# The last stage of a four-stage network on one core in a new order: the third batch quantised beside the last scores, the last batch normalised by ScalarE, the last pair worked tile by tile on two engines

## The chip, the cores and the metric

The kernel runs on one core of a Trainium2 chip. A core has five engines with queues of their own, which meet only by semaphores: TensorE (PE, with its weight loads as PEld), VectorE (DVE), ScalarE (ACT), GpSimd (POOL) and SyncE (SP), which here issues the DMA transfers. Every engine works through its own instructions in the order in which they are written: an instruction that waits holds up everything behind it on that engine. PE reads SBUF and writes PSUM (eight banks), POOL can't read PSUM. The metric is the device time of one execution in microseconds (us).

## The reference

The input is four batches of 512 tokens with 128 features. Four residual blocks follow one another: causal attention with 16 heads, a layer of 8 experts of which each token uses 2, causal attention with 16 query heads and one key head, and a gated feed-forward layer in FP4. Only the last two matter here. The last one:

```python
def fp4_quant_dequant(x):            # in blocks of 16 along the features
    scale = max(max(|block|) / 6.0, 1e-12)
    q = nearest of 0, 0.5, 1, 1.5, 2, 3, 4, 6 to |x / scale|
    return q * sign(x) * scale
def fp4_linear(x, w):
    return fp4_quant_dequant(x) @ fp4_quant_dequant(w).T
gate, up = fp4_linear(x, w_gate), fp4_linear(x, w_up)      # 352 features each
return fp4_linear(silu(gate) * up, w_down)                 # back to 128 features
x = x + ffn(layernorm(x))
```

## The kernel before

The tokens of a batch are four tiles of 128, so the last stage has 16 tiles, 0 to 15, and 8 pairs of tiles, 0 to 7. All four batches stay in SBUF in `x`. The whole network is one list of named steps (`network_order`); each engine goes through the list and issues its own part of each step, so the list fixes the order on every engine. Semaphores carry the dependences.

The second attention (stage A1) works through rounds of four head groups. `S` are scores of queries against keys (their maxima, line 828, on DVE), `ST` are the turned scores: PE writes them into two banks in turn, ACT makes powers of them (line 715), PE multiplies with the values (`PV`, line 632), ACT copies the result (line 756), PE turns it (`OT`, line 670), DVE normalises it into `on_all` (`OT`, lines 847 and 848). Behind the fourth group come `ONT` (turn), `WO` (output weights) and on DVE the sum into `x` (line 856). I write OT3.0 for group 0 of batch 3.

The last stage (stage F) has these steps:

- `LN`: DVE takes mean and variance of four tiles (lines 1135, 1138), POOL makes `rstd` of them (1151, 1152).
- `NORM`: DVE normalises four tiles into `xn` (1145), four instructions.
- `QX`: the FP4 quantisation of a batch: DVE finds block scales and powers of two (seven instructions, 963 to 980), POOL rounds with an addition, a subtraction and a multiplication (985, 986, 990).
- `XT`: PE turns `xn` (1517) into the shared bank `misc`, ACT copies it out (1572).
- `GU`: PE multiplies a tile with the gate and up weights (1535), ACT makes silu (1581), or tanh while the attention still needs the exponential (tiles under `LONE` = 6, 1579). `HH`: DVE multiplies gate and up (1618; two instructions for tiles under 6, 1615 and 1616).
- `QH`: the FP4 quantisation of a pair of tiles, six instructions on DVE (1631 to 1635, 979, 980) and three on POOL (985, 986, 990).
- `HT`: PE turns a quantised tile (1548), ACT copies it (1589, 1590). `DN`: PE multiplies a pair with the down weights and adds `x` by a multiplication with the identity (1558, 1560). `DA`: ACT writes the pair to `x` (1594).

The order around these steps is made by `fp4_order`. From tile 6 on the pattern of a pair m is: GU of pair m+1, QH of m, HH of m+1, DA of m-2, HT and DN of m-1. The part up to tile 6 is merged into the last attention rounds by `merged`, which spreads the shorter of two lists evenly over the longer. The shared bank `misc` is handed on by `take`: the next step of PE that writes it first waits until the last one's reader is done:

```python
        def take(s, value):

            if free[0]:
                pe.wait_ge(*free[0])
            free[0] = (s, value)
```

Behind the last step of a batch SP stores that batch of `x` with one transfer (line 1696).

Of the kernel before, what the change touches and what calls it, by code (L numbers as in the profile page):

```python
# [189 lines left out]
def fp4_order():  # L190


    pairs = NB // 2

    def hidden(m):
        b, t = m // pairs, 2 * (m % pairs)
        if 2 * m < LONE:
            return [("GU", b, t, 0), ("HH", b, t, 0), ("GU", b, t + 1, 0), ("HH", b, t + 1, 0)], []
        return [("GU", b, t, 0), ("GU", b, t + 1, 0)], [("HH", b, t, 0), ("HH", b, t + 1, 0)]

    def rest(m):
# [4 lines left out]
    for m in range(B * pairs):
        b, k = m // pairs, m % pairs
        if k == pairs - 1 and b + 1 < B:
            o.append(("XT", b + 1, 0, 0))
            if b and b + 2 < B:  # L210
                o.append(("LN", b + 2, 0, 0))
        if m == LONE // 2 - 1:
            o.append(("DA", 0, 0, 0))
        made, read = hidden(m + 1) if m + 1 < B * pairs else ([], [])
        if k == 0 and b < 2:
            o += [(n, b + 1, 0, 0) for n in ("NORM", "QX")]
# [759 lines left out]

# [837 lines left out]
```

## Time and profile before

| | |
|---|---|
| median of 3 runs | 690.12 us (689.91 to 692.48) |
| the profiled execution, its own time | 691.6 us |
| its span, first to last instruction | 689.8 us |
| busy over the span: PE, DVE, ACT, POOL | 577.1, 467.0, 338.9, 222.2 us |
| mean granted TensorE clock | 0.964 of full speed |

The span is what the trace shows; 1.8 us of the profiled execution's time lie around it. An engine's share of the whole span is an average over four different stages, so the last stage (from some 583 us on) is read by itself.

### The profile page before, as it was taken

Reading aid. Unit: us, or ns where it says so; the run is one execution under the profiler, and the core shown is the slowest. Engines: PE = TensorE matmul, PEld = TensorE weight load, DVE = VectorE, ACT = ScalarE, POOL = GpSimd, SP = SyncE. Lnnn points to the kernel's source line nnn. Section 1 sums busy time; section 2 is a strip of 40 time slices with the busy share of each in tenths; the row PEclk is TensorE's granted clock in tenths of the full one; section 3 lists DMA queues with packets and bytes.
Section 4 is the critical chain, followed back from the end, with each engine's and each line's share of the span. In section 5 each row is a group of like instructions: output and inputs, shape, how many; then the busy total and the mean of one; then the engine's idle time right before and its main releaser. Section 6 shows DMA issues by size and latency. Waiting matters only on the chain.

```text
span 689.8 us, 12898 instructions
## 1 busy us (share of the span) xinstructions
PE 577.1 (84%) x4502; PEld 388.9 (56%) x4502; DVE 467.0 (68%) x1155; ACT 338.9 (49%) x654; POOL 222.2 (32%) x224
## 2 busy tenths in 40 slices
...
DMA packets 51294, 53.43 MB, mean 77 GB/s; under 512 B 6975, under 2 KB 44081, under 8 KB 51201
## 3 DMA queue, kind: packets, MB, share of 16 engines
...
## 4 chain that ended last, share of the span: by engine, by line
PE 38%; DVE 15%; POOL 4%; issue 3%; ACT 3%; DMA 1%; SPq 1%; POOLq 0%; DVEq 0%; ACTq 0%
PE ps L632 5%; PE ps L1251 5%; DVE mx L828 4%; PE ps L613 4%; PE ps L589 4%; PE ps L1239 2%; PE ps L1535 2%; PE ps L658 2%; PE ps L1230 1%; PE ps L592 1%; ACT pT L715 1%; DVE xn L1145 1%; PE ps L616 1%; PE ps L1232 1%; PE ps L1231 1%
## 5 line engine op out<-in xcount | busy, mean ns | idle before, releaser
L828 DVE TENSOR_REDUCE mx<-ps 128x2 f32<-128x1024 f32 (+2 forms) x192 | 196.1, 1041 | 65.7 <-PE ps L592 64.8
L715 ACT ACTIVATE pT<-ps 128x512 f32<-128x512 f32 x320 | 182.9, 596 | 53.2 <-PE ps L616 49.7
L592 PE MATMUL ps<-mask_qk,identb 128*128 128x128 bf16 (+2 forms) x352 | 87.5, 249 | 0.0
L616 PE MATMUL ps<-mask_kq,identb 128*128 128x128 bf16 (+1 forms) x320 | 81.5, 255 | 0.0
L632 PE MATMUL ps<-pT,vA 128*32 128x512 f32 (+3 forms) x1024 | 77.0, 435 | 1.4 <-ACT pT L715 1.4
L613 PE MATMUL ps<-stB,kA 128*128 128x512 bf16 (+3 forms) x256 | 61.6, 307 | 11.3 <-ACT pT L715 10.7
L613 PE MATMUL ps<-stB 128*128 128x512 bf16 (+3 forms) x256 | 61.4, 306 | 5.7 <-ACT pT L715 4.3
L589 PE MATMUL ps<-kA,stA 128*128 128x512 bf16 (+3 forms) x256 | 57.6, 307 | 9.5 <-DVE mx L828 8.4
L589 PE MATMUL ps<-stA 128*128 128x512 bf16 (+3 forms) x256 | 58.1, 309 | 7.9 <-DVE mx L828 4.2
L632 PEld LDWEIGHTS ps<-pT,vA 128*32 128x32 f32 x1024 | 40.1, 110 | 31.3 <-issue 20.1
L1275 ACT ACTIVATE pT<-ps 128x512 f32<-128x512 f32 x46 | 27.4, 595 | 61.2 <-PE ps L1233 61.2
L1251 PE MATMUL ps<-w_sb,pT 128*128 x368 | 49.5, 278 | 0.8 <-ACT pT L1285 0.8
L1251 PEld LDWEIGHTS ps<-w_sb,pT 128*128 128x128 f32 x368 | 45.4, 194 | 1.9 <-issue 1.8
L756 ACT ACTIVATE oT<-ps 128x512 f32<-128x512 f32 x32 | 19.1, 597 | 48.6 <-PE ps L632 48.6
L613 PEld LDWEIGHTS ps<-stB,kA 128*128 128x128 bf16 x256 | 21.6, 100 | 37.3 <-ACT pT L715 25.1
L589 PEld LDWEIGHTS ps<-stA 128*128 128x128 bf16 x256 | 24.1, 100 | 28.2 <-issue 11.8
L589 PEld LDWEIGHTS ps<-kA,stA 128*128 128x128 bf16 x256 | 23.7, 100 | 26.8 <-DVE mx L828 10.2
L616 PEld LDWEIGHTS ps<-mask_kq,identb 128*128 128x128 bf16 x320 | 31.7, 99 | 11.1 <-issue 1.6
L613 PEld LDWEIGHTS ps<-stB 128*128 128x128 bf16 x256 | 22.2, 99 | 27.4 <-ACT pT L715 14.9
L592 PEld LDWEIGHTS ps<-mask_qk,identb 128*128 128x128 bf16 x352 | 35.3, 100 | 2.3 <-issue 0.6
L722 ACT ACTIVATE mrow<-ps 12x512 bf16<-12x512 f32 x32 | 18.6, 580 | 28.5 <-PE ps L640 28.2
L869 POOL TENSOR_TENSOR part<-q,part 128x512 bf16<-128x512 f32 x8 | 9.2, 1162 | 61.6 <-ACT part L746 61.6
...
## 6 DMA issues: line engine op xcount, KB each, us to landing
...
```

The lines of the kernel that those rows point to most:

```text
L589: pe.matmul(ps[:, bank, at:at + w], stA[:, 0, h, qb * P:w], kk[:, 0:w], start=(at == 0), stop=False)
L592: last = pe.matmul(diagonal, identb[:], mask_qk[:].unsqueeze(1).broadcast_to([P, per, P]), start=False, stop=True)
L613: last = pe.matmul(bank[:, at:at + w], kk[:, kb * P:(kb + 1) * P], stB[:, 0, h, kb * P:T], start=(at == 0), stop=False)
L616: last = pe.matmul(blocks, identb[:], mask_kq[:].unsqueeze(1).broadcast_to(blocks.shape), start=False, stop=True)
L632: last = pe.matmul(ps[VW * j:VW * (j + 1), O_BANK, kb * P:T], vA[:, kb, g * HG + j if layer == 0 else 0, :], pT[:, g % 2, j, off:off + w], ...
L658: pe.matmul(misc[0:m, :], w[:], xnT[:], start=True, stop=True).then_inc(a[name.lower()], 1)
L715: act.activation(dst_, src, ACT.Exp, scale=SCALE).then_inc(a["ex"], 1)
L722: act.activation(mrow[32 * (g % 2):32 * (g % 2) + 3 * HG, :], misc[0:3 * HG, :], ACT.Copy).then_inc(a["negm"], 1)
L756: act.activation(oT[:], ps[:, O_BANK, :], ACT.Copy).then_inc(a["oTs"], 1)
L828: nc.vector.tensor_reduce(mx[:, g % 2, qb, heads[0]:heads[0] + nh], src, AX.X, ALU.max).then_inc(a["maxd"], 1)
L1251: pe.matmul(o, hT[:, n % 2, c * P:(c + 1) * P], w2e[:, bass.ds(tiles[n] + c * D, D)], start=(c == 0), stop=False)
L1275: act.activation(h_sb[:, n % 2, :], ps[:, S_BANK[1] + n % 2, :], ACT.Gelu).then_inc(M["ge"], 1)
```

## The change

`fp4_order` is written out by hand and gives three lists: one is merged into the attention's last rounds up to WO of batch 2, the second into the rest of them, the third follows. Third batch (batch 2): LN, NORM and QX now stand in the second list, as do QH of pair 2 and HT and DN of pairs 0 and 1. From tile 6 on, HT and DN of pair m-1 stand ahead of GU of pair m+1. NORM of batch 3 is done by ACT, in two passes of four instructions: subtract the mean (`negm`, which POOL makes), multiply by `rstd`. The last pair is quantised tile by tile: QA (tile 14) on DVE and POOL, QB (tile 15) on DVE alone. `KEEP` is 16 matmuls of constants on PE, whose result nobody reads, between DN of pair 6 and HT of tile 14. The last batch is stored in two halves. Three PSUM banks are chosen by other limits.

```diff
-    o = [("XT", 0, 0, 0), ("LN", 1, 0, 0)] + hidden(0)[0]
-    for m in range(B * pairs):
-        b, k = m // pairs, m % pairs
-        if k == pairs - 1 and b + 1 < B:
...
-        o += made + [("QH", b, k, 0)]
-        o += read
-        if m > LONE // 2 - 1:
-            o.append(("DA", (m - 2) // pairs, (m - 2) % pairs, 0))
-        if m:
-            o += rest(m - 1)
...
+    def down(m):
+        return of("HT", 2 * m, 2 * m + 1) + pair("DN", m)
+
+    one = whole("XT", 0) + whole("LN", 1) + lone(0, 1) + whole("NORM", 1) + whole("QX", 1) + lone(2, 3) + pair("QH", 0)
+    one += whole("XT", 1) + lone(4)
+    two = lone(5) + whole("LN", 2) + pair("QH", 1) + down(0) + whole("NORM", 2) + pair("DA", 0) + pair("QH", 2) + whole("QX", 2)
+    two += down(1) + pair("DA", 1)
+    o = whole("LN", 3) + of("GU", 6, 7) + of("HH", 6, 7) + whole("XT", 2) + whole("NORM", 3) + down(2)
+    o += of("GU", 8, 9) + pair("QH", 3) + whole("QX", 3) + of("HH", 8, 9) + pair("DA", 2) + down(3)
+    o += of("GU", 10, 11) + pair("QH", 4) + of("HH", 10, 11) + pair("DA", 3) + whole("XT", 3) + down(4)
+    o += of("GU", 12, 13) + pair("QH", 5) + of("HH", 12, 13) + pair("DA", 4) + down(5)
+    o += of("GU", 14, 15) + pair("QH", 6) + of("HH", 14) + [("QA", 3, 1, 0)] + of("HH", 15) + [("QB", 3, 1, 0)]
+    o += pair("DA", 5) + down(6) + [("KEEP", 0, 0, 0)] + pair("DA", 6) + down(7) + pair("DA", 7)
+    return one, two, o
...
-    beside, rest = upto(of("F", fp4_order()), ("F", "GU", LONE // NB, LONE % NB, 0))
-    return o + merged(of("A1", steps1[B] + steps1[B + 1]), beside) + rest
+    added, ahead, rest = (of("F", steps) for steps in fp4_order())
+    turned = steps1[B] + steps1[B + 1]
+    third = turned.index(("WO", B - 2, 0, 0)) + 1
+    return o + merged(of("A1", turned[:third]), added) + merged(of("A1", turned[third:]), ahead) + rest
...
+        def block_powers(v, n, sc, top, inv, tmp):
+
+            n_, y = n // BLK, tmp[:, 0, 0:n]
+            blocks, eng = v.rearrange("p (k c) -> p k c", c=BLK), nc.vector
+            link(eng, eng.tensor_reduce(top, blocks, AX.X, ALU.max, apply_absolute_value=True))
+            link(eng, eng.scalar_tensor_tensor(sc, top, 1.0 / 6.0, fixed[:, 0:1].broadcast_to(sc.shape), ALU.mult, ALU.max))
+            link(eng, eng.reciprocal(inv, sc))
+            link(eng, eng.scalar_tensor_tensor(y.rearrange("p (k c) -> p k c", c=BLK), blocks, 1.0 - 2.0 ** -24,
+                                               inv.unsqueeze(2).broadcast_to([P, n_, BLK]), ALU.mult, ALU.mult))
...
+            elif name == "KEEP":
+
+                for s, value in ((R["hh"], NT - 1), (R["hb"], NT // 2)):
+                    pe.wait_ge(s, value)
+                    for _ in range(8):
+                        pe.matmul(ps[:, S_BANK[0], :], identb[:], identb[:].unsqueeze(1).broadcast_to([P, NB, P]), start=True, stop=True)
...
+            if name == "NORM" and b == B - 1:
+                act.wait_ge(N["rstd"], 3 * B + b + 1)
+                act.wait_ge(N["xt"], 3 * B + b)
+                for k in range(NB):
+                    ins = act.activation(xn[:, k, :], x[:, b * NB + k, :], ACT.Identity, bias=negm[:, k:k + 1])
+                ins.then_inc(setup["su_took"], 1)
+                act.wait_ge(setup["su_took"], 7)
+                for k in range(NB):
+                    ins = act.activation(xn[:, k, :], xn[:, k, :], ACT.Copy, scale=rstd[:, k:k + 1])
+                ins.then_inc(N["norm"], 1)
...
+            elif name in ("QA", "QB"):
+
+                m, k = b * 2 + t, "AB".index(name[1])
+                dve.wait_ge(R["hh"], 2 * m + k + 1)
+                dve.wait_ge(R["hq"], m - 1)
+                c, n_ = slice(k * I, (k + 1) * I), I // BLK
+                sc = qs[:, 1 + m % 2, 0, k * n_:(k + 1) * n_]
+                top, inv = (scales_at(m)[:, (2 * k + j) * n_:(2 * k + j + 1) * n_] for j in range(2))
+                tmp = tmp_h[:, m % 2, :, c]
+                block_powers(hh[:, m % 2, k, :], I, sc, top, inv, tmp)
+                if k == 0:
+                    powers_of_two(tmp[:, 0], tmp[:, 1]).then_inc(R["hb"], 1)
+                else:
+                    link(v, powers_of_two(tmp[:, 0], tmp[:, 1]))
+                    dve.wait_ge(R["ht"], 2 * m - 2)
+                    link(v, on_grid(v, I, tmp))
+                    scaled(v, I, hq[:, 2 * t + 1, :], sc, tmp).then_inc(R["hb"], 1)
...
+                if b == B - 1:
+                    pool.wait_ge(N["stat"], 3 * B + b + 1)
+                    nc.gpsimd.tensor_tensor(negm[:], fixed[:, 2:3].broadcast_to([P, NB]), mv[:, :, 0], ALU.subtract)
...
+            elif name == "QA":
+                m, tmp = 2 * b + t, tmp_h[:, 1, :, 0:I]
+                pool.wait_ge(R["hb"], m + 1)
+                pool.wait_ge(R["ht"], (b - 1) * NB + 2 * t + 2)
+                link(nc.gpsimd, on_grid(nc.gpsimd, I, tmp))
+                scaled(nc.gpsimd, I, hq[:, 2 * t, :], qs[:, 1 + m % 2, 0, 0:I // BLK], tmp).then_inc(R["hq"], 1)
...
-            for b in range(B):
+            for b in range(B - 1):
                 sp.wait_ge(R["done"], (b + 1) * (NB // 2))
                 sp.dma_start(ov[:, b], x[:, b * NB:(b + 1) * NB, :]).then_inc(out_done, 16)
-            sp.wait_ge(out_done, 16 * B)
+            for k in range(2):
+                sp.wait_ge(R["done"], (B - 1) * (NB // 2) + k + 1)
+                sp.dma_start(ov[:, B - 1, 2 * k:2 * k + 2], x[:, NT - NB + 2 * k:NT - NB + 2 * k + 2, :]).then_inc(out_done, 16)
+            sp.wait_ge(out_done, 16 * (B + 1))
```

Three places in the order of the engines follow. Rows name line, operation, and out<-in; lines of the new kernel are its own (977 to 980, 985, 986 are QH's six instructions there, 1640 and 1641 HH, 843 and 844 OT, 1151 NORM, 959 the first of QX, 1523 XT, 1541 GU, 1557 HT, 1573 and 1575 DN).

DVE, at the first quantised pair (pair 0) in the attention's last rounds; before:

```order
L1615 SCALAR_TENSOR_TENSOR w_sb<-w_sb,ps 128x352 [waits si_r]
L1616 SCALAR_TENSOR_TENSOR w_sb<-w_sb,ps 128x352 [waits dve_seq]
L847 RECIPROCAL rec<-ps 128x16 [waits ont_1,ot_1]
L848 TENSOR_TENSOR on_all<-ps,rec 128x4x32 [waits dve_seq]
L1631 TENSOR_REDUCE ps<-w_sb 128x44 [waits hh_r]
L1632 SCALAR_TENSOR_TENSOR qs<-ps,fixed 128x44 [waits dve_seq]
L1633 RECIPROCAL ps<-qs 128x44 [waits dve_seq]
L1635 SCALAR_TENSOR_TENSOR stA<-w_sb,ps 128x704 [waits dve_seq]
L979 TENSOR_SCALAR stA<-stA 128x704 [waits dve_seq]
L980 TENSOR_SCALAR stA<-stA 128x704 [waits dve_seq]
```

and now:

```order
L1640 SCALAR_TENSOR_TENSOR w_sb<-w_sb,ps 128x352 [waits si_r]
L1641 SCALAR_TENSOR_TENSOR w_sb<-w_sb,ps 128x352 [waits dve_seq]
L977 TENSOR_REDUCE ps<-w_sb 128x44 [waits hh_r]
L978 SCALAR_TENSOR_TENSOR qs<-ps,fixed 128x44 [waits dve_seq]
L979 RECIPROCAL ps<-qs 128x44 [waits dve_seq]
L980 SCALAR_TENSOR_TENSOR stA<-w_sb,ps 128x704 [waits dve_seq]
L985 TENSOR_SCALAR stA<-stA 128x704 [waits dve_seq]
L986 TENSOR_SCALAR stA<-stA 128x704 [waits dve_seq]
L843 RECIPROCAL rec<-ps 128x16 [waits ont_1,ot_1]
L844 TENSOR_TENSOR on_all<-ps,rec 128x4x32 [waits dve_seq]
```

QH of pair 0 has moved from behind OT3.0 to ahead of it.

DVE, at OT3.2, between QH of pair 1 and QX of batch 2; before, from OT3.2 on:

```order
L847 RECIPROCAL rec<-ps 128x16 [waits ot_1]
L848 TENSOR_TENSOR on_all<-ps,rec 128x4x32 [waits dve_seq]
L1145 SCALAR_TENSOR_TENSOR xn<-x,mv,rstd 128x128 [waits xt,rstd]
L1145 SCALAR_TENSOR_TENSOR xn<-x,mv,rstd 128x128 x3
L847 RECIPROCAL rec<-ps 128x16 [waits ot_1]
L848 TENSOR_TENSOR on_all<-ps,rec 128x4x32 [waits dve_seq]
L963 TENSOR_REDUCE qs<-xn 128x32 [waits xq_r,norm]
L966 SCALAR_TENSOR_TENSOR qs<-qs,fixed 128x32 [waits dve_seq]
```

and now, from the end of QH of pair 1 to OT3.2 and the first of QX:

```order
L986 TENSOR_SCALAR stA<-stA 128x704 [waits dve_seq]
L1151 SCALAR_TENSOR_TENSOR xn<-x,mv,rstd 128x128 [waits xt,rstd]
L1151 SCALAR_TENSOR_TENSOR xn<-x,mv,rstd 128x128 x3
L977 TENSOR_REDUCE ps<-w_sb 128x44 [waits hq_r,hh_r]
L978 SCALAR_TENSOR_TENSOR qs<-ps,fixed 128x44 [waits dve_seq]
L979 RECIPROCAL ps<-qs 128x44 [waits dve_seq]
L980 SCALAR_TENSOR_TENSOR stA<-w_sb,ps 128x704 [waits dve_seq]
L985 TENSOR_SCALAR stA<-stA 128x704 [waits dve_seq]
L986 TENSOR_SCALAR stA<-stA 128x704 [waits dve_seq]
L843 RECIPROCAL rec<-ps 128x16 [waits ot_1]
L844 TENSOR_TENSOR on_all<-ps,rec 128x4x32 [waits dve_seq]
L959 TENSOR_REDUCE qs<-xn 128x32 [waits xq_r,norm]
```

NORM of batch 2 has moved from behind OT3.2 to ahead of it, and QH of pair 2 from behind the sum into x to between the two.

PE, from XT of batch 3 on; before:

```order
L1517 MATMUL ps<-ident,xn 128x128 x4
L1535 MATMUL ps<-wguT,part 128x352 x4
L1548 MATMUL ps<-ident,w_sb 128x128 x2
L1548 MATMUL ps<-ident,w_sb 96x128
L1548 MATMUL ps<-ident,w_sb 128x128 x2
L1548 MATMUL ps<-ident,w_sb 96x128
L1558 MATMUL ps<-wdT,vraw 128x128 x3
L1560 MATMUL ps<-x,ident 128x128
```

and now:

```order
L1523 MATMUL ps<-ident,xn 128x128 x4
L1557 MATMUL ps<-ident,w_sb 128x128 x2
L1557 MATMUL ps<-ident,w_sb 96x128
L1557 MATMUL ps<-ident,w_sb 128x128 x2
L1557 MATMUL ps<-ident,w_sb 96x128
L1573 MATMUL ps<-wdT,vraw 128x128 x3
L1575 MATMUL ps<-x,ident 128x128
L1573 MATMUL ps<-wdT,vraw 128x128 x3
L1575 MATMUL ps<-x,ident 128x128
L1541 MATMUL ps<-wguT,part 128x352 x4
```

GU of tiles 12 and 13 stood directly behind XT and ahead of HT of tiles 8 and 9; it now stands behind HT of tiles 8 and 9 and behind DN of that pair.

## Rows read from the trace of the kernel before

**Rows 1.** Busy time by stage: window, its length, each engine, clock, DMA
```profile
640.00:650.00 10.00, 7.90 (x38) 5.29 (x38) 9.73 (x18) 3.23 (x10) 9.60 (x8) 1.00 0.09 26
```

**Rows 2.** DVE timeline, 603 to 621 us (start, duration, instruction, idle before)
```profile
603.69 0.26 DVE L847 RECIPROCAL rec<-ps 128x16 f32<-128x16 f32 x1 [0.41 <-PE ps L670]
...
604.19 0.88 DVE L1631 TENSOR_REDUCE ps<-w_sb 128x44 f32<-128x704 f32 x1
...
607.30 0.53 DVE L980 TENSOR_SCALAR stA<-stA 128x704 f32<-128x704 f32 x1
...
616.04 0.89 DVE L1631 TENSOR_REDUCE ps<-w_sb 128x44 f32<-128x704 f32 x1
...
620.50 0.38 DVE L1138 BATCH_NORM_AGGREGATE mv<-stats 128x2 f32<-128x6 f32 x4
```

**Rows 3.** PE timeline, 604 to 613 us
```profile
604.42 0.63 PE L1517 MATMUL ps<-ident,xn 128*128 128x128 f32 x4
...
612.03 1.45 PE L1535 MATMUL ps<-wguT,part 128*128 128x352 f32 x4 [1.17 <-DVE w_sb L1616]
```

**Rows 4.** Timeline of DVE and POOL, 640 to 651 us
```profile
640.85 0.86 DVE L1631 TENSOR_REDUCE ps<-w_sb 128x44 f32<-128x704 f32 x1
...
645.72 1.67 POOL L985 TENSOR_TENSOR stA<-stA 128x704 f32<-128x704 f32 x1
...
645.77 5.24 DVE L1145 SCALAR_TENSOR_TENSOR xn<-x,mv,rstd 128x128 f32<-128x128 f32 x4
...
649.21 1.38 POOL L990 TENSOR_TENSOR w_sb<-stA,qs 128x704 f32<-128x704 f32 x1
```

**Rows 5.** DVE timeline, 626 to 635 us
```profile
626.01 1.14 DVE L1145 SCALAR_TENSOR_TENSOR xn<-x,mv,rstd 128x128 f32<-128x128 f32 x4 [1.15 <-POOL rstd L1152]
...
630.93 0.68 DVE L963 TENSOR_REDUCE qs<-xn 128x32 f32<-128x512 f32 x1
...
634.00 0.68 DVE L856 TENSOR_TENSOR x<-ps,x 128x512 f32<-128x512 f32 x1
```

**Rows 6.** PE timeline, 626 to 629 us
```profile
626.65 2.36 PE L632 MATMUL ps<-pT,vA 128*32 128x512 f32 x32 [0.75 <-ACT pT L715]
```

**Rows 7.** All instructions of L836: shortest, median and longest in ns
```profile
L836 DVE TENSOR_TENSOR mpart<-fixed,mx x32: 143/176/1003, 39.3 to 582.4; 128x16 bf16<-128x16 f32 x32
```

**Rows 8.** Timeline of the last pairs, 662 to 688 us
```profile
662.21 1.59 POOL L990 TENSOR_TENSOR w_sb<-stA,qs 128x704 f32<-128x704 f32 x1
...
664.83 0.82 PE L1548 MATMUL ps<-ident,w_sb 128*128 128x128 f32 x6
...
666.34 0.91 PE L1558 MATMUL ps<-wdT,vraw 128*128 128x128 f32 x6 [0.70 <-ACT vraw L1590]
...
668.20 2.53 PE L1535 MATMUL ps<-wguT,part 128*128 128x352 f32 x8
...
671.27 0.52 DVE L1618 TENSOR_TENSOR w_sb<-ps,w_sb 128x352 f32<-128x352 f32 x1 [0.66 <-ACT w_sb L1581]
...
686.74 0.38 ACT L1594 ACTIVATE x<-ps 128x256 f32<-128x256 f32 x1 [3.87 <-PE ps L1560]
```

**Rows 9.** PE timeline, 658 to 665 us
```profile
658.25 1.12 PE L1517 MATMUL ps<-ident,xn 128*128 128x128 f32 x4 [4.30 <-POOL xn L990]
...
660.05 4.94 PE L1535 MATMUL ps<-wguT,part 128*128 128x352 f32 x8 [0.69 <-ACT part L1572]
```

**Rows 10.** PE in half microseconds: length, busy, granted clock, DMA
```profile
664.50:665.00 0.50, 0.50 (x4) 0.76 0.00 0
```

**Rows 11.** DVE groups by shape: busy us, mean ns, idle before
```profile
L986 DVE TENSOR_TENSOR pT<-pT 128x352 f32<-128x352 f32 x1 | 0.5, 526 | 0.0
```

**Rows 12.** PE timeline at 424 us, two matmuls of L621 in a row
```profile
424.52 0.59 PE L621 MATMUL ps<-identb 128*128 128x512 bf16 x2
```

**Rows 13.** ACT groups by shape, 560 to 690 us
```profile
L715 ACT ACTIVATE pT<-ps 128x512 f32<-128x512 f32 x63 | 35.8, 598 | 7.4 <-PE ps L616 6.4
...
L1589 ACT ACTIVATE vraw<-ps 128x256 f32<-128x256 f32 x16 | 6.2, 386 | 7.8 <-PE ps L1548 7.8
```

More of the change, by code:

```diff
@@ L190, in fp4_order @@
 def fp4_order():
[L193 to L201, printed above, removed]
-        b, k = m // pairs, m % pairs
-        return [("HT", b, 2 * k, 0), ("HT", b, 2 * k + 1, 0), ("DN", b, k, 0)]
-    o = [("XT", 0, 0, 0), ("LN", 1, 0, 0)] + hidden(0)[0]
@@ L206, in fp4_order @@
-    for m in range(B * pairs):
-        b, k = m // pairs, m % pairs
-        if k == pairs - 1 and b + 1 < B:
[L209 to L216, printed above, removed]
-        o += made + [("QH", b, k, 0)]
-        o += read
-        if m > LONE // 2 - 1:
-            o.append(("DA", (m - 2) // pairs, (m - 2) % pairs, 0))
-        if m:
-            o += rest(m - 1)
-        if k == pairs - 1 and b + 2 < B:
-            o += [(n, b + 2, 0, 0) for n in (("NORM", "QX") if b else ("LN",))]
@@ L225, in fp4_order, with of, lone, pair @@
-    m = B * pairs - 1
-    return o + rest(m) + [("DA", n // pairs, n % pairs, 0) for n in (m - 1, m)]
+    def of(name, *tiles):
+        return [(name, n // NB, n % NB, 0) for n in tiles]
+    def lone(*tiles):
+        return [step for n in tiles for step in of("GU", n) + of("HH", n)]
+    def pair(name, m):
+        return [(name, 2 * m // NB, m % (NB // 2), 0)]
+    def whole(name, b):
+        return [(name, b, 0, 0)]
+    def down(m):
+        return of("HT", 2 * m, 2 * m + 1) + pair("DN", m)
@@ L1497, in turn_bank @@
         def turn_bank(n):
-            return ps[:, O_BANK, :] if n % 2 and n > LONE - 4 else misc
+            return ps[:, O_BANK, :] if n % 2 and n >= LONE - 1 else misc
         def down_at(m):
-            if m < LONE // 2 - 2:
+            if m < LONE // 2 - 1:
                 return ps[:, S_BANK[1], 0:2 * P].rearrange("p (k c) -> p k c", k=2)
@@ L1507, in scales_at @@
         def scales_at(m):
-            return ps[:, S_BANK[1] + 1, m % 2 * 2 * P:(m % 2 + 1) * 2 * P] if m < 2 else ps[:, ST_BANK[1], m % 2 * 2 * P:(m % 2 + 1) * 2 * P]
+            return ps[:, S_BANK[1] + 1, m % 2 * 2 * P:(m % 2 + 1) * 2 * P] if 2 * m < LONE else ps[:, ST_BANK[1], m % 2 * 2 * P:(m % 2 + 1) * 2 * P]
         def fp4_tensor(pe, take, name, b, t, u):
@@ L1531, in fp4_tensor @@
                 if n == LONE + 1:
-                    pe.wait_ge(R["hb"], LONE // 2 - 1)
-                    pe.wait_ge(R["done"], LONE // 2 - 2)
+                    pe.wait_ge(R["hb"], LONE // 2)
+                    pe.wait_ge(R["done"], LONE // 2 - 1)
                 for c in range(2):
@@ L1598, in fp4_vector @@
             n = b * NB + t
-            if name in ("LN", "NORM"):
+            if name == "LN" or name == "NORM" and b < B - 1:
                 norm_vector(dve, 3 * B + b, name, b, (A[1]["xdone"], b + 1))
```

20 lines of the change are left out of this document (9 added, 11 removed).

## The prediction

> **What bounds it now.** I read the busy time by stage first. After the attention rounds, VectorE (DVE) is the busy engine: 9.73 of 10 us from 640 on, GpSimd (POOL) 9.60 beside it [rows 1]. Then the timeline, for who waits for whom, with names from the step list: batch b, tile n (0 to 15), pair m (0 to 7). QH of a pair is 3.65 us of DVE (604.19 to 607.83) [rows 2], then some 4.95 of POOL (1.67 + 1.67 + 1.39 and gaps, 645.72 to 650.59) [rows 4]. The end is a chain: POOL hands over pair 4 (QH4) at 663.80, HT8 starts at 664.83, the next GU at 668.20, the second HH of that pair ends at 671.79, QH7 and its POOL part follow, and the last DA starts at 686.74 [rows 8].
>
> One behaviour decides much. NORM3 took 5.24 us while POOL ran its three operations, NORM2 1.14 with POOL idle [rows 4, 5]: a DVE operation with two operands in SBUF waits until the running POOL operation ends.
>
> **The sum, against the profiled execution** (span 689.8, 691.6 with what lies around it; the median of the runs, 690.12, is 1.5 below that, so I add the difference in span to 690.1).
>
> *Place one, 603 to 608.* QH0 now stands ahead of OT3.0 on DVE. HH3 ended at 603.28 (603.69 less 0.41 idle) [rows 2], so QH0 runs 603.3 to 606.95 and OT3.0's two operations (604.19 - 603.69 = 0.5) end at 607.5. PE's next step in the shared bank, XT1, went at 604.42 [rows 3]; it now waits until 607.55, and the scores, GU4 and PV3.1 queue behind it: +3.1. Back comes HH4's place: it no longer waits behind WO2's addition, which cost PE 1.17 idle [rows 3]. LN2 (619.69 to 620.88, 1.2 [rows 2]) has moved ahead of OT3.1 and QH1. QH1, at 616.04 before [rows 2], I place at 618.9 (+3.1 - 1.2 + 1.0).
>
> *Place two, 619 to 635.* QH1 ends at 622.55 and NORM2 follows at once, just as POOL starts QH1's part. So NORM2 costs 5.24 as NORM3 did, not 1.14. QH2 (3.65) ends at 631.45, and only then does OT3.2 (0.5) run, which PE had ready some 3 us before. HT2 waits for it in the shared bank, with the last two scores and PV3.3 queued behind. HT2 (half of 0.82 [rows 8]), its copies (some 0.6) and two exponentials (0.6 each) [rows 13] later, PV3.3 starts at 634.25 against 626.65 [rows 6]: +7.6. From PV3.3 to the sum into x took 634.00 - 626.65 = 7.35; DN1 (668.20 - 666.34 = 1.86 [rows 8]) now stands in it, partly where PE waits for DVE: between 0 and 1.86, I take 1.0, less 0.3 for QX2, which the sum waited for. x of batch 3 ends at 643.0 against 634.68 [rows 5]: **+8.3**.
>
> *What that bought.* Before, QX2 (630.93 to 634.00 [rows 5]) and QH2 lay on DVE ahead of QH3, which started at 640.85 [rows 4]. Now LN3 (1.2) and HH6, HH7 (0.5 each and a wait of 0.5) follow the sum: QH3 at 645.75. **+4.9**.
>
> *Batch 3.* NORM3 moves to ScalarE, eight operations on 128x128. The trace has none of that form; the nearest, twice as wide, is 0.386 [rows 13], so 0 to 3.1. At either end it is done by 649, before DVE asks (QH3 ends at 649.4): priced at nothing, QH3 hides it. The Trainium skill (ScalarE: Activation LUTs, What ACT_TABLE_LOAD costs) gives 280 ns + 0.833 per element with a pointer operand, 93 of it overlapping: by it some 2.4 us; no run here shows it yet. QX3 now runs right behind QH3, beside QH3's POOL part. Alone QX takes 3.1 [rows 5]. Its operations with two SBUF operands wait: the tiny ones too, as the tiny L836 takes up to 1003 ns against 176 [rows 7]. Three POOL operations then end ahead of its last three: 6.5 in all, bounds 3.1 and 6.9. QX3 ends at 655.85 (654.2 before: NORM3's 5.24 is saved, but QX3 pays 3.4 and HH8, HH9 come after it). HH8, HH9 (1.0), QH4 (3.65), and POOL hands over pair 4 at 665.45 against 663.80 [rows 8]: **+1.65**.
>
> *From there to the end.* Before: 689.8 - 663.80 = 26.0. In the new order GU12, GU13 stand behind DN4 on PE, one pair closer than before. So QH6, not QH7, waits for POOL's pair 4:
> - HT8 to the second HH: 671.79 - 664.83 = 6.97 [rows 8]; nothing else is left for DVE.
> - Clock: PE idles 4.7 us ahead of HT8. Before, 4.30 idle was followed by the 1.2 GHz level: GU pairs in 4.94 instead of 2.53 until 664.75 [rows 8 to 10]. HT, DN and GU at that level would cost 0.85 + 1.85 + 2.4 = 5.1; as the level returns on the way, I take 2.5 (bounds 0 and 5.1).
> - QH6 3.65, POOL 5.0. QA and QB fall under it and behind it: QA's last operation waits for POOL's end, POOL takes half a pair (2.6), QB's own on_grid and scaling take 3 x 0.526 [rows 11]; HT15 could go 5.0 after POOL's end.
> - HT12 to the end of DN6: 668.20 - 664.83 = 3.37, and half of what DN costs at the lower level (3.87 idle ahead of the last DA against 1.86 [rows 8]), 1.0.
> - KEEP comes next on PE and both its waits are over by then. Two such matmuls in a row take 0.59 with the filling of the first [rows 12], so 16 take less than 4.7; I take 3.5. HT14 stands behind them and HT15 has been ready for a while.
> - HT14 to the end of DN7 3.37, the DA 0.4, the last store and wait 689.8 - 687.12 = 2.7.
>
> Together 6.97 + 2.5 + 3.65 + 5.0 + 4.4 + 3.5 + 3.37 + 0.4 + 2.7 = 32.5, that is +6.5. **Sum: 1.65 + 6.5 = +8.1, so 698.**
>
> A rule weighed: the POOL rows keep their 1.67 and 1.38 while DVE waits [rows 4], so I add nothing to POOL. The Trainium skill (SBUF — State Buffer, SBUF: two separate sides) says the shared port pair is an exclusive lock that whoever comes first holds for a whole instruction, so POOL would be late too when DVE is first: three or four short operations per QX, by it some 1 us more. I go by the rows.
>
> **Rivals.**
> *The offload pays (faster).* Place: the shared bank at OT3.0 and OT3.2. If PE's steps behind them wait less than I think, so that x of batch 3 is done by 637 (+2.3 instead of +8.3), and QX3 meets no POOL (3.1), QX3 ends at 646.4 and HH9, waiting for GU9, at some 648.5; POOL hands over pair 4 at 657. With the clock high (less 3.5) and KEEP hidden (less 3.5) the end is 657 + 25.5 = 682.5; with half of these 686. The point is that hand-over: from 654 on down it decides alone, from 661 with clock and KEEP. For it: HH4's wait goes, NORM3's 5.24 leaves DVE, and the last pair's POOL part is halved. Against: the order of the rows, which names the waits.
> *A draw.* NORM2 slips by POOL and the clock holds: 2.7 + 3.5 less gives 692, and with KEEP ending before QB another 2 less, 690.
> *The change doesn't do what it says: QA and QB don't shorten the end.* This is in the sum: from POOL's pair 6 on it takes 14.4, against 26.0 - 8.0 - 4.2 - 5.0 = 8.8 from pair 7.
> *Worse.* PE's two waits of 3 us (XT1, HT2) each bring the lower clock within the scores, PV3 at twice its 2.36: 703.
>
> **How the numbers follow.** The forecast's kind (slower, 694 to 704) has 0.6, the draw 0.22, the offload 0.15, worse 0.03. The likeliest is 698, its own range 694 to 704. The range reaches from 687, the upper edge of the offload, to 704: the offload and worse are outside. Less than 0.5% (3.5 us) is about what a measurement of this kernel cannot tell from no change; so faster 0.15, same 0.22, slower 0.63.
>
> **What would show it.** XT1's four transposes near 607.5 behind QH0; NORM2's four at some 5 us with POOL busy; HT2 waiting for L844 (OT3.2); the sum into x of batch 3 near 643; QX3 at over 5 us; PE idle some 4.7 us ahead of HT8 and DVE idle 4 or more ahead of HH12; the 16 matmuls of KEEP directly behind DN6 and ahead of HT14. The prediction is wrong if x of batch 3 is done by 638, or if DVE goes from QH5 to HH12 with no such wait.

## The result, and the profile after

The changed kernel took 700.43 us (median of 10 runs, 698.03 to 702.3), the kernel before 692.31 us in the runs beside them (689.91 to 694.9, 10 runs): a ratio of 1.0116, 95% interval 1.0093 to 1.0139. The ratio stands for 8.0 us. The forecast, 698.0 from the 690.12 shown then, stood for a ratio of 1.0114. Ratios are taken over fast runs, which leaves out one run below, of the six of e10 (958.87 us, mean granted clock 0.567).

The two profiled spans differ by less, 696.2 against 689.8. Before reading on, one thing has to be put right. The last thing that VectorE finishes ahead of the changed stretch is the sum into x of batch 1, and all that leads up to it is the same in both kernels. Before, and then after (timeline of VectorE; start, duration, engine and line, operation, and in brackets the idle time ahead with its releaser):

```profile
567.60 0.69 DVE L856 TENSOR_TENSOR x<-ps,x 128x512 f32<-128x512 f32 x1
```

```profile
565.84 0.69 DVE L852 TENSOR_TENSOR x<-ps,x 128x512 f32<-128x512 f32 x1
```

It ended at 568.29 and at 566.53: this execution was 1.76 us ahead before any changed instruction ran. In the profiles of all the kernels below that sum ended anywhere from 566.50 to 571.63. So I count from it: from its end to the end of the span it is 121.51 us before and 129.67 after, **+8.16**, which agrees with the ratio. To set a time of this trace beside the prediction's, add 1.76.

The front half of the stretch after the change (timeline, all engines mixed, in order of time); the rows answer to [rows 2 to 7]:

```profile
601.11 0.89 DVE L977 TENSOR_REDUCE ps<-w_sb 128x44 f32<-128x704 f32 x1
...
605.38 1.09 PE L1523 MATMUL ps<-ident,xn 128*128 128x128 f32 x4 [3.00 <-DVE on_all L844]
...
617.58 0.88 DVE L977 TENSOR_REDUCE ps<-w_sb 128x44 f32<-128x704 f32 x1
...
621.13 5.27 DVE L1151 SCALAR_TENSOR_TENSOR xn<-x,mv,rstd 128x128 f32<-128x128 f32 x4
...
630.15 0.29 DVE L844 TENSOR_TENSOR on_all<-ps,rec 128x128 f32<-128x128 f32 x1
...
630.59 0.52 PE L1557 MATMUL ps<-ident,w_sb 128*128 128x128 f32 x3 [2.95 <-DVE on_all L844]
...
632.71 2.36 PE L628 MATMUL ps<-pT,vA 128*32 128x512 f32 x32 [0.36 <-ACT pT L711]
...
640.61 0.69 DVE L852 TENSOR_TENSOR x<-ps,x 128x512 f32<-128x512 f32 x1 [3.55 <-PE ps L678]
...
644.04 0.90 DVE L977 TENSOR_REDUCE ps<-w_sb 128x44 f32<-128x704 f32 x1
...
644.32 1.28 ACT L1584 ACTIVATE xn<-x,negm 128x128 f32<-128x128 f32 x4 [0.30 <-POOL rstd L1158]
...
645.63 1.28 ACT L1588 ACTIVATE xn<-xn,rstd 128x128 f32<-128x128 f32 x4
...
647.60 0.68 DVE L959 TENSOR_REDUCE qs<-xn 128x32 f32<-128x512 f32 x1
...
651.27 1.94 POOL L996 TENSOR_TENSOR w_sb<-stA,qs 128x704 f32<-128x704 f32 x1
...
651.27 0.69 DVE L969 TENSOR_TENSOR rq<-xn,qs 128x512 f32<-128x512 f32 x1
...
652.00 1.49 DVE L985 TENSOR_SCALAR rq<-rq 128x512 int32<-128x512 int32 x1
...
653.52 0.43 DVE L986 TENSOR_SCALAR rq<-rq 128x512 f32<-128x512 f32 x1
```

Here QH0 (601.11) runs at once behind HH3, and XT1 stands 3.00 us, released by L844, which is OT3.0's second operation. NORM2 (621.13) takes 5.27 us against 1.14 [rows 5]. HT2 (630.59) again waits 2.95 us for L844, this time OT3.2's. The sum into x of batch 3 (640.61) comes 74.77 us after that of batch 1, where it was 66.39 [rows 5]. ScalarE's eight operations of NORM3 take 2.59 us and end at 646.91, ahead of QX3 (647.60); QX3 lasts until 653.95.

The tail after the change (timeline), which answers to [rows 8]:

```profile
662.36 1.38 POOL L996 TENSOR_TENSOR w_sb<-stA,qs 128x704 f32<-128x704 f32 x1
...
663.80 1.54 PE L1557 MATMUL ps<-ident,w_sb 128*128 128x128 f32 x6 [4.44 <-POOL w_sb L996]
...
668.97 2.96 PE L1541 MATMUL ps<-wguT,part 128*128 128x352 f32 x8
...
671.28 0.53 DVE L1643 TENSOR_TENSOR w_sb<-ps,w_sb 128x352 f32<-128x352 f32 x1 [6.59 <-ACT w_sb L1606]
...
681.69 1.54 PE L1557 MATMUL ps<-ident,w_sb 128*128 128x128 f32 x6 [4.01 <-POOL w_sb L996]
...
686.44 0.52 DVE L996 TENSOR_TENSOR w_sb<-stA,qs 128x352 f32<-128x352 f32 x1
...
686.86 3.64 PE L1564 MATMUL ps<-identb 128*128 128x512 bf16 x16
...
690.34 0.82 PE L1557 MATMUL ps<-ident,w_sb 128*128 128x128 f32 x6
...
693.62 0.38 ACT L1619 ACTIVATE x<-ps 128x256 f32<-128x256 f32 x1 [1.76 <-PE ps L1575]
```

POOL hands over pair 4 at 663.74. HT8 takes 1.54 us instead of 0.82, the next GU pair 2.96 instead of 2.53. VectorE stands still for 6.59 us ahead of HH12. QB, the last VectorE work, ends at 686.96; KEEP's 16 matmuls start at 686.86 and hold HT14 until 690.34. The clock in this stretch (windows: the window, its length, busy time of TensorE, its weight loads, VectorE, ScalarE and GpSimd, granted clock, DMA share, GB/s): 

```profile
684.00:686.00 2.00, 2.00 (x11) 2.00 (x10) 1.90 (x4) 0.00 (x0) 0.71 (x1) 0.50 0.00 0
686.00:688.00 2.00, 2.00 (x12) 1.35 (x11) 0.93 (x2) 0.38 (x1) 0.00 (x0) 0.78 0.00 0
688.00:690.00 2.00, 2.00 (x11) 0.94 (x10) 0.00 (x0) 0.00 (x0) 0.00 (x0) 1.00 0.23 66
```

The clock was at its lower level (0.50, that is 1.2 GHz) until 686 and went back to the upper as KEEP began; whether because of it, an experiment must say.

### The profile page after: what moved, and what is told of

The parts are those of the page before. It is cut to its first block, busy times and chain, and to the rows that moved or that the text cites. A ratio compares the mean times of both kernels' runs of the same rounds, so it can differ in the third digit from the quotient of the medians.

```text
span 696.2 us, 12948 instructions
## 1 busy us (share of the span) xinstructions
PE 579.8 (83%) x4518; PEld 391.8 (56%) x4518; DVE 474.5 (68%) x1160; ACT 341.7 (49%) x662; POOL 220.4 (32%) x225
## 4 chain that ended last, share of the span: by engine, by line
PE 38%; DVE 16%; POOL 4%; issue 3%; ACT 3%; DMA 1%; SPq 1%; POOLq 0%; DVEq 0%; ACTq 0%
PE ps L1257 5%; PE ps L628 5%; DVE mx L824 4%; PE ps L585 4%; PE ps L609 3%; PE ps L1245 2%; PE ps L654 2%; PE ps L1541 2%; DVE xn L1151 1%; PE ps L1236 1%; PE ps L588 1%; PE ps L1573 1%; PE ps L1238 1%; PE ps L1237 1%; PE ps L1239 1%
## 5 line engine op out<-in xcount | busy, mean ns | idle before, releaser
L1245 PE MATMUL ps<-ident,pT 128*128 128x128 f32 x184 | 28.6, 279 | 0.0
```

The costliest lines, as they stand in the source:

```text
L1245: last = pe.transpose(ps[:, ST_BANK[0], c * P:(c + 1) * P], h_sb[:, n % 2, c * P:(c + 1) * P], ident[:])
```

## The experiments

**Theories.** A: the loss is a sum of places where an engine's queue, taken in order, stands behind one late step: XT1 and HT2 behind VectorE's copies OT, GU12 behind HT8 and so behind GpSimd, HT14 behind KEEP. B: it is the wait of VectorE for GpSimd (NORM2, QX3). C: it is TensorE's lower clock, and KEEP earns its place by raising it. D: waits in front are given back before the tail. The later letters stand in the expectations.

Beside the ratio to the kernel before I give two lengths from each profile, cut at the moment at which POOL hands over pair 4: the **front**, from the sum of batch 1 to there, and the **tail**, from there to the end of the span.

| kernel | ratio | 95% interval | front, us | tail, us |
|---|---|---|---|---|
| before | 1 | | 95.51 | 26.00 |
| changed | 1.0116 | 1.0093 to 1.0139 | 97.21 | 32.46 |
| e1, GU ahead | 1.0026 | 1.0005 to 1.0047 | 97.21 | 25.65 |
| e2, no KEEP | 1.0070 | 1.0045 to 1.0095 | 97.23 | 29.07 |
| e3, QH0 behind OT3.0 | 1.0092 | 1.0060 to 1.0123 | 94.09 | 32.24 |
| e4, NORM2 ahead of QH1 | 1.0099 | 1.0060 to 1.0137 | 96.27 | 30.60 |
| e5 = e1 + e2 | 0.9964 | 0.9938 to 0.9989 | 97.29 | 22.29 |
| e6 = e1 + e2 + e3 | 0.9911 | 0.9878 to 0.9944 | 94.09 | 22.08 |
| e7, before + last pair tile by tile | 0.9932 | 0.9907 to 0.9957 | 95.50 | 21.70 |
| e8, before + NORM3 on ScalarE | 0.9953 | 0.9923 to 0.9982 | 93.89 | 23.77 |
| e9 = e7 + e8 | 0.9907 | 0.9879 to 0.9935 | 93.89 | 21.53 |
| e10 = e6 + QH2 behind OT3.2 | 0.9878 | 0.9843 to 0.9913 | 91.51 | 21.90 |
| e11, the new order alone | 1.0084 | 1.0054 to 1.0114 | 97.27 | 29.50 |

Kernels that agree up to the hand-over agree in the front to 0.08 us (changed, e1, e2, e5), though their spans start from sums of batch 1 that lie 3.3 us apart: that is what the common zero buys.

**e1: GU12 to GU15 ahead of the turns of pairs 4 and 5.**

```diff
-    ... + whole("XT", 3) + down(4)
-    o += of("GU", 12, 13) + pair("QH", 5) + of("HH", 12, 13) + pair("DA", 4) + down(5)
-    o += of("GU", 14, 15) + pair("QH", 6) + ...
+    ... + whole("XT", 3)
+    o += of("GU", 12, 13) + down(4) + pair("QH", 5) + of("HH", 12, 13) + pair("DA", 4)
+    o += of("GU", 14, 15) + down(5) + pair("QH", 6) + ...
```

> The changed kernel with one difference: on TensorE and ScalarE the first products and the Silu of tiles 12 and 13 stand ahead of the turns and second products of pair 4 (HT8, HT9, DN4) again, and those of tiles 14 and 15 ahead of pair 5's; VectorE's and GpSimd's rows are untouched. Theory A (the loss sits in the tail: TensorE's queue holds GU12 behind HT8, which waits for GpSimd, so VectorE stands still for 6.59 us): VectorE's wait ahead of HH12 falls from 6.59 us to under 1 us, pair 6 is scaled from about 666 us of the span instead of 673, GpSimd then paces the tail (QH5 ends 669.65), and the span falls from 696.2 to about 691.5, a ratio to the kernel before of 1.005. Theory B (the loss sits ahead of the tail, in VectorE's normalisation beside GpSimd and in TensorE's waits for the attention copies): the tail only trades one wait for another, the span stays within 1 us of 696.2, ratio 1.011. Theory C (the half clock costs it): the span falls only by the low-clock excess of GU12 and GU13, about 1.5 us, ratio 1.009.

Measured: 1.0026; the tail falls from 32.46 to 25.65, more than the 4.7 us of theory A (696.2 less 691.5). The timeline of e1:

```profile
662.04 2.63 PE L1541 MATMUL ps<-wguT,part 128*128 128x352 f32 x8 [0.88 <-ACT part L1597]
...
665.61 0.88 PE L1557 MATMUL ps<-ident,w_sb 128*128 128x128 f32 x6 [0.93 <-POOL w_sb L996]
...
666.41 0.95 DVE L1643 TENSOR_TENSOR w_sb<-ps,w_sb 128x352 f32<-128x352 f32 x2
...
681.88 3.62 PE L1564 MATMUL ps<-identb 128*128 128x512 bf16 x16
...
685.34 0.82 PE L1557 MATMUL ps<-ident,w_sb 128*128 128x128 f32 x6
```

GU12 to GU13 (662.04) run while POOL still works on pair 4; HH12 and HH13 (666.41, two in 0.95 us) follow QH5 with no wait at all, and HT8 (0.88) is back at the upper clock, which the expectation had not counted. Theory A holds for this place and B and C fall as the main cause: nothing in the front moved, and 6.8 us went. KEEP still stands between 681.88 and HT14.

**e2: no KEEP.**

```diff
-    o += pair("DA", 5) + down(6) + [("KEEP", 0, 0, 0)] + pair("DA", 6) + down(7) + pair("DA", 7)
+    o += pair("DA", 5) + down(6) + pair("DA", 6) + down(7) + pair("DA", 7)
```

> The changed kernel without KEEP, that is without the 16 matmuls of the identity whose products nobody reads. Theory A (KEEP stands directly ahead of HT14 in TensorE's queue with nothing left to wait for): HT14 starts when QB is done, 686.96 instead of 690.34, the clock is high there anyway since TensorE worked from 681.69 on, and the span falls by 3.4 us to about 692.8, ratio 1.0067. Theory C (KEEP pays for itself in the clock): without it HT14 to DN7 run at the half clock, some 2.2 us longer (0.7 us for the turns, 1.5 for the products), so that the span falls by only 1.2 us, ratio 1.010. Theory B (the tail doesn't matter): nothing, ratio 1.0116.

Measured: the tail falls by 3.39 us, the ratio to 1.0070. TensorE's timeline of e2, from DN6's last products on:

```profile
688.45 1.49 PE L1573 MATMUL ps<-wdT,vraw 128*128 128x128 f32 x6
...
690.16 0.85 PE L1557 MATMUL ps<-ident,w_sb 128*128 128x128 f32 x6
...
692.37 0.83 PE L1573 MATMUL ps<-wdT,vraw 128*128 128x128 f32 x6
```

DN6's products still run at the lower clock (1.49 us for six), HT14 right behind them takes 0.85 and DN7's products 0.83: the clock was back without KEEP; TensorE had been at work without a pause since 684.99. So KEEP cost its whole length and gave nothing; theory C falls for it.

**e3: QH0 behind OT3.0.** Only the order on VectorE and GpSimd changes.

```diff
+    o.remove(("F", "QH", 0, 0, 0))
+    o.insert(o.index(("A1", "OT", 3, 0, 0)) + 1, ("F", "QH", 0, 0, 0))
```

> The changed kernel with QH0 moved behind the attention's copy OT3.0 on VectorE and GpSimd; TensorE's and ScalarE's rows are untouched. OT3.0's VectorE part then ends at about 602.7 instead of 605.24, and TensorE's wait of 3.00 us ahead of XT1 is under 1 us. Theory A1 (that wait delays the whole last stage, since TensorE's queue behind it holds GU4, the scores and PV3.1): QH1 starts about 2.7 us earlier than 617.58 and the span falls by 2 to 3 us, ratio 1.008. Theory D (the last scores and ScalarE's exponentials pace this stretch, and the wait is given back before QH1): QH1 within 0.7 us of 617.58, span within 1 us of 696.2, ratio 1.011.

Measured: the front falls by 3.12 us, the ratio to 1.0092; by the runs alone (the intervals overlap with the changed kernel's) this gain would not be safe, but the front lengths repeat to 0.08 us. XT1 in e3:

```profile
604.15 0.63 PE L1527 MATMUL ps<-ident,xn 128*128 128x128 f32 x4 [0.44 <-DVE on_all L848]
```

0.44 us of waiting instead of 3.00, and 0.63 for the four turns instead of 1.09. QH1 starts 47.37 us after the sum of batch 1 instead of 51.05: 3.68 earlier, more than expected, because the lower clock behind the wait went with it (its share is worked out under e11). At the hand-over 3.12 of it are left. Theory A1 holds, D falls.

**e4: NORM2 ahead of QH1**, where GpSimd does little.

```diff
+    o.remove(("F", "NORM", 2, 0, 0))
+    o.insert(o.index(("A1", "OT", 3, 1, 0)) + 1, ("F", "NORM", 2, 0, 0))
```

> The changed kernel with the normalisation of batch 2 (NORM2) moved ahead of QH1 on VectorE, where GpSimd has nothing large to do; every other row is untouched. Theory B (NORM2 takes 5.27 us for its four rows only because GpSimd works on QH1 beside it): its group takes about 1.1 us, after a wait of under 1 us for the root that GpSimd makes, QH1 starts about 2 us later, QH2 ends about 2.5 to 3 us earlier than 629.95, and if VectorE paces the stretch the span falls by 2 to 3 us, ratio 1.008. Theory A (the loss sits in the tail and in the waits of TensorE): NORM2 gets shorter, but the attention's last part (PV3.3, WO3) starts no more than 1 us earlier and the span falls by less than 1 us, ratio 1.011.

Measured: 1.0099, the front shorter by 0.94 us only. VectorE's timeline of e4:

```profile
623.90 1.14 DVE L1155 SCALAR_TENSOR_TENSOR xn<-x,mv,rstd 128x128 f32<-128x128 f32 x4 [1.00 <-POOL rstd L1162]
...
631.07 1.43 DVE L989 TENSOR_SCALAR stA<-stA 128x704 int32<-128x704 int32 x1
...
632.53 1.59 DVE L990 TENSOR_SCALAR stA<-stA 128x704 f32<-128x704 f32 x1
```

NORM2 takes 1.14 us where GpSimd is idle: B's mechanism is shown. But now QH2's two last operations fall beside GpSimd's pair 1 and take 1.43 and 1.59 us instead of 0.53 each, and NORM2 waits 1.00 for GpSimd's root. Of 4.1 us, 1.0 for the root and 2.0 for QH2 go back at once; x of batch 3 is done 0.93 earlier. A's number holds. The other 1.9 us of this execution lie in the tail, where HT8 took 1.19 us and HT12 0.88 instead of 1.54, with the same steps ahead of them: that is the clock, and no run ties it to the edit. The ratio shows only 1.2 us in all.

**e5: e1 and e2 together. e6: e5 with e3.** The diffs are those above.

> The changed kernel with both edits on its tail: the first products of tiles 12 to 15 ahead of the turns of pairs 4 and 5, and no KEEP. Theory A (the tail's loss is these two places of TensorE's queue, and they add up): the step from GpSimd's hand-over of pair 4 to the end, 32.5 us in the changed kernel and 25.7 with the first edit alone, falls by the 2.9 us for which HT14 stood behind KEEP there (685.34 against QB's end at 682.41), to about 22.8; ratio to the kernel before 0.9985. Theory C (with the earlier products KEEP is what keeps the clock up for HT14 to DN7): TensorE stood 2.05 us ahead of HT12 and DN6 ran at the half clock there, so without KEEP HT14 to DN7 run at it too, 2.2 us longer, and the step is about 25; ratio 1.0015.

> The changed kernel with three edits: the first products of tiles 12 to 15 ahead of the turns of pairs 4 and 5, no KEEP, and QH0 behind the attention's copy OT3.0. Theory A (the waits add up along one chain): from GpSimd's hand-over of pair 4 to the end about 22.8 us, and that hand-over 3 us earlier against the x of batch 1 than in the changed kernel (3.1 in the run with QH0 alone moved), a ratio of about 0.994 to 0.995, below the kernel before. Theory D (what is won in front is taken up by a later wait as soon as the tail is shorter): no more than the two edits on the tail give, ratio 0.998 to 1.0015.

Measured: e5 0.9964 and a tail of 22.29 us (A: 22.8, C: 25); e6 0.9911, its front 3.12 us shorter as in e3, its tail 22.08. The edits add up, and e6 beats the kernel before. In e5 HT14 stood directly behind DN6 and took 1.17 us, then DN7's products ran at the upper clock:

```profile
682.80 1.17 PE L1557 MATMUL ps<-ident,w_sb 128*128 128x128 f32 x6
...
685.03 0.83 PE L1573 MATMUL ps<-wdT,vraw 128*128 128x128 f32 x6
```

So what theory C claims is at most 0.35 us here (1.17 less 0.82), not 2.2.

**e7: the kernel before with the last pair tile by tile.** Its functions for QA and QB, HT15's wait and the split store as in the change; and in the order:

```diff
-    return o + rest(m) + [("DA", n // pairs, n % pairs, 0) for n in (m - 1, m)]
+    o.remove(("QH", 3, 1, 0))
+    for step, mark in ((("QA", 3, 1, 0), ("HH", 3, 2, 0)), (("QB", 3, 1, 0), ("HH", 3, 3, 0))):
+        o.insert(o.index(mark) + 1, step)
+    return o + [("DA", 3, 0, 0)] + rest(7) + [("DA", 3, 1, 0)]
```

> The kernel before with one part of the change alone: the last pair tile by tile (QA and QB, HT15 waiting for QB), its first half's addition ahead of HT14 and the store of the last batch in two halves; no KEEP, order otherwise as before. Theory A (this part shortens the end by itself): QB ends at about 680.6 of the kernel before's span, HT14 no later than its 681.02, and from there 5.9 us instead of 8.8 as in the changed kernel, so the span falls by about 3 us, ratio 0.9955. Theory E (QA and QB on VectorE beside GpSimd's pair 6 wait for its operations and hand over no earlier): HT14 at 682 to 683, the span falls by 1 us or less, ratio 0.9985 to 1.

Measured: 0.9932, the tail 21.70 us instead of 26.00. The timeline of e7 at its end:

```profile
676.46 0.50 PE L1563 MATMUL ps<-ident,w_sb 128*128 128x128 f32 x3
...
678.09 0.53 DVE L1002 TENSOR_TENSOR w_sb<-stA,qs 128x352 f32<-128x352 f32 x1
...
678.67 0.55 PE L1563 MATMUL ps<-ident,w_sb 128*128 128x128 f32 x3 [1.71 <-DVE w_sb L1002]
...
679.95 0.84 PE L1573 MATMUL ps<-wdT,vraw 128*128 128x128 f32 x6
```

HT14 starts 14.46 us after the hand-over instead of 17.22 (681.02 before); HT15 follows when QB is done (678.62), and DN7 runs at the upper clock (0.84 for six; 1.65 before). A holds, and is exceeded by the clock's share. But the 4.3 us are not all due to working tile by tile: e7, like the change, also moves ScalarE's DA of pair 6 ahead of HT14. In the kernel before, DN7 waited for that DA:

```profile
682.92 1.65 PE L1558 MATMUL ps<-wdT,vraw 128*128 128x128 f32 x6 [1.02 <-ACT x L1594]
```

So up to 1.02 us of the gain lie in this wait, and 1.8 in DN7 itself, which took 3.78 us before and takes 1.96 here at the upper clock. No run moves that DA or splits the store alone, so the share of the tile-by-tile work by itself stays open.

**e8: the kernel before with NORM3 on ScalarE** (negm by GpSimd, eight operations by ScalarE, as in the change).

```diff
+            if name == "NORM" and b == B - 1:
...
+                for k in range(NB):
+                    ins = act.activation(xn[:, k, :], x[:, b * NB + k, :], ACT.Identity, bias=negm[:, k:k + 1])
...
-            if name in ("LN", "NORM"):
+            if name == "LN" or name == "NORM" and b < B - 1:
```

> The kernel before with one part of the change alone: the last batch normalised by ScalarE (with the four negated means made by GpSimd); order as before. Theory B (a normalisation on VectorE beside GpSimd costs its full 5.24 us on the path): QX3 starts about 2.7 us earlier than 651.04, when ScalarE's 2.6 us end, takes its 3.1 us and the span falls by 2.5 us or more, ratio 0.996 or less. Theory F (the wait for GpSimd only moves from NORM3 to QX3, since GpSimd's pair 3 runs until 650.59 whoever asks): QX3 starts earlier, takes over 4.5 us, ends at about 653 instead of 654.2, and the span falls by 0.5 to 1.5 us, ratio 0.998 to 0.9993.

Measured: 0.9953, the front shorter by 1.62 us and the tail by 2.23. The timeline of e8:

```profile
649.92 0.69 DVE L964 TENSOR_REDUCE qs<-xn 128x32 f32<-128x512 f32 x1 [2.95 <-ACT xn L1574]
...
651.25 0.93 DVE L969 TENSOR_TENSOR qs<-qs,fixed 128x32 f32<-128x32 f32 x1
...
653.74 0.89 DVE L1642 TENSOR_REDUCE ps<-w_sb 128x44 f32<-128x704 f32 x1
...
657.87 0.66 PE L1518 MATMUL ps<-ident,xn 128*128 128x128 f32 x4 [2.39 <-POOL xn L991]
```

VectorE waits 2.95 us for ScalarE; QX3 starts 2.37 earlier than before, counted from batch 1, and one of its small operations still waits for GpSimd (0.93, before 0.19). QX3 lasts 3.8 us, until QH4 starts at 653.74, instead of 3.1: F's wait is there, but gives back 0.7 of the 2.37, and QX3 stays under F's 4.5. F's total is too small: XT3 now waits 2.39 us instead of 4.30 [rows 9], its turns take 0.66 instead of 1.12, and the tail starts nearer to the upper clock. B's total is right, by another way than B's.

**e9: e7 and e8 together.**

> The kernel before with two parts of the change: the last pair tile by tile with the split store, and the last batch normalised by ScalarE; the order otherwise as before, no KEEP. Theory A (the parts sit at different places of one chain and add up): GpSimd hands over pair 4 1.6 us earlier than in the kernel before, as in the run with ScalarE's normalisation alone, and from there to the end takes 21.7 us, as in the run with the pair alone, against 26.0; the ratios .9932 and .9953 add up to .9885. Theory G (2.2 of the 3.9 us that ScalarE's normalisation won came from the higher clock in the tail, at places that the pair alone also wins): only the 1.6 us of the hand-over are added, ratio 0.991.

Measured: 0.9907, front 93.89 (as e8), tail 21.53 (as e7). Theory G holds: the tails do not add (4.47 us shorter, 4.30 in e7 and 2.23 in e8). Both had already won the upper clock for DN7 (six products in 0.84 us in e7, 0.94 in e8, 1.65 before).

**e10: e6 with QH2 behind OT3.2 and QX2.**

```diff
+    o.remove(("F", "QH", 1, 0, 0))
+    o.insert(o.index(("F", "QX", 2, 0, 0)) + 1, ("F", "QH", 1, 0, 0))
```

> The changed kernel with four edits: the three of the run before (first products ahead, no KEEP, QH0 behind OT3.0), and QH2 behind OT3.2 and QX2 on VectorE and GpSimd. Theory A (the wait of 2.95 us at OT3.2 is on the path like the one at OT3.0): the wait ahead of HT2 falls to about 1 us, QX2 runs without GpSimd beside it in 3.1 us instead of 5.9, x of batch 3 is done about 2 us earlier, ratio 0.988. Theory D (QH2 lands between QX2 and OT3.3 and holds OT3.3 instead): x of batch 3 within 0.7 us of the run before it, ratio 0.991.

Measured: 0.9878, the fastest of all, 8.4 us below the kernel before. In e10:

```profile
625.29 0.68 DVE L963 TENSOR_REDUCE qs<-xn 128x32 f32<-128x512 f32 x1
...
625.52 0.52 PE L1561 MATMUL ps<-ident,w_sb 128*128 128x128 f32 x3 [0.39 <-DVE on_all L848]
...
628.37 0.89 DVE L981 TENSOR_REDUCE ps<-w_sb 128x44 f32<-128x704 f32 x1
```

HT2 waits 0.39 us instead of 2.95, QX2 runs from 625.29 to QH2's start at 628.37, 3.1 us, and x of batch 3 is done 2.04 us earlier than in e6. A holds: the second wait was on the path like the first.

**e11: the new order alone**, with pair 7 whole on GpSimd, NORM3 on VectorE, one store, no KEEP.

```diff
-    o += of("GU", 14, 15) + pair("QH", 6) + of("HH", 14) + [("QA", 3, 1, 0)] + of("HH", 15) + [("QB", 3, 1, 0)]
-    o += pair("DA", 5) + down(6) + [("KEEP", 0, 0, 0)] + pair("DA", 6) + down(7) + pair("DA", 7)
+    o += of("GU", 14, 15) + pair("QH", 6) + of("HH", 14, 15) + pair("QH", 7)
+    o += pair("DA", 5) + down(6) + pair("DA", 6) + down(7) + pair("DA", 7)
```

> The changed kernel's order alone: the steps in its new places, GpSimd making the whole of pair 7 and VectorE normalising batch 3 (ahead of QH3) as in the kernel before, one store for the last batch, no KEEP. Theory A (the change is a sum of an order that loses and two parts that win): 1.0116 of the changed kernel, less 0.005 for KEEP, plus 0.007 and 0.005 for the two parts, 1.018. Theory H (in the new order the two parts win little: the end waits for other things, and a normalisation on VectorE ahead of QH3, where GpSimd is idle, costs only some 1.1 us): 1.007 to 1.011.

Measured: 1.0084, theory H. The two parts that win 6.1 us in the old order (e9 against before: 115.42 against 121.51 in all) win 0.5 in the new one (e2 against e11: 126.30 against 126.77). Two rows of e11 say why:

```profile
647.56 1.14 DVE L1150 SCALAR_TENSOR_TENSOR xn<-x,mv,rstd 128x128 f32<-128x128 f32 x4 [0.17 <-POOL rstd L1157]
...
691.34 0.88 PE L1553 MATMUL ps<-ident,w_sb 128*128 128x128 f32 x6 [0.58 <-POOL w_sb L995]
```

NORM3 on VectorE takes 1.14 us in the place that the new order gives it, and HT14 waits 0.58 us for the whole of pair 7, since DN6 had only just ended: there was little left to win. e11 also sizes the clock at XT1: its XT1 started as late as in the changed kernel (38.85 us after batch 1 in both) but took 0.63 us instead of 1.09, and QH1 came 1.11 us earlier (49.94 against 51.05). So 1.1 of e3's 3.68 us were clock, 2.6 the wait. e2 did not have this luck (its XT1 took 1.09), so the 0.5 is too small: x of batch 3 was done 1.13 us earlier in e11, but QH3 started at the same time (77.59 against 77.53 after batch 1), since NORM3's 1.14 lie ahead of it there. At the same clock the two parts would win some 1.6 us (0.47 + 1.11, an estimate), most of it NORM3's.

## Why the prediction was right, point by point

- **The total and its two halves.** Forecast 1.65 in front and 6.5 in the tail; measured 97.21 - 95.51 = 1.70 and 32.46 - 26.00 = 6.46. e1, e2 and e3 show that the named places carry it: 6.8, 3.4 and 3.1 us when one is undone, together more than the 8.2 lost, as the change also holds parts that win.
- **Place one.** OT3.0 ends at 607.0 (605.24 + 1.76) for 607.5, XT1 starts at 607.1 for 607.55, QH1 at 619.3 for 618.9. Here a step was missed: the term was made without the lower clock, which did come with this wait, as the rival "worse" has it, and cost 1.1 us up to QH1 (e11). Without it QH1 would have stood at 618.2, so the other terms up to there were 0.7 too high, and most of the miss did not show: that is luck. The rest of that rival did not come: PV3.1 kept its 2.36 us, and HT2's turns took 0.52 behind their wait as in e10 without it.
- **Place two.** NORM2 5.27 for 5.24, its cause shown by e4. HT2 at 632.35 for 632.05, PV3.3 at 634.47 for 634.25, x of batch 3 at 643.06 for 643.0. e10 shows that this wait counted.
- **What it bought.** QH3 at 645.8 for 645.75.
- **Batch 3.** NORM3 2.59 us on ScalarE, hidden by QH3. QX3 6.35 for 6.5. From the Trainium skill (ScalarE: Activation LUTs, What ACT_TABLE_LOAD costs) the prediction had worked out an estimate of 2.4 us for the eight operations; the trace is 8% above it, with a semaphore between the two groups of four.
- **The weighed rule.** I added nothing to POOL; that was wrong in kind and harmless in size. POOL's L996 took 1.94 us beside QX3 (651.27) against 1.38 (662.36): VectorE's L969 started with it. The prediction's own rows held a sign of it: L990 takes 1.59 us in [rows 8] and 1.38 in [rows 4]. The Trainium skill (SBUF — State Buffer, SBUF: two separate sides), by which whoever is first holds the shared ports for a whole instruction, has this direction too; the trace agrees, with 0.56 us for each of QX2 and QX3 in place of the 1 us that I worked out.
- **The tail.** HT8 to HH13 9.19 for 9.47; QH6 and its POOL part 8.61 for 8.65; HT12 to the end of DN6 5.2 for 4.4, because DN6 ran wholly at the lower clock and not half; KEEP 3.48 for 3.5, directly behind DN6 as said; HT14 to the end 5.9 for 6.47. That these misses cancel is luck.
- **The rivals.** "The offload pays" needed x of batch 3 by 637: it failed at OT3.0 and OT3.2, where the prediction put its point, and e8 shows that it does pay (3.3 us by the ratio) where the order leaves it its old place. That QA and QB don't shorten the end is true of the new order (0.4 us of tail, e2 against e11) and not of the old one: there e7, with DA of pair 6 and the clock in it, wins 4.7 us by the ratio. The prediction did not say this.
